# Ternary weight quantisation in an attention and feed-forward kernel: magnitude against scale minus magnitude, without a spread half scale

## What was changed

VectorE's four passes are put in another order and one of them reads other tiles. Before: mask = magnitude > half scale; times scale; minus magnitude; plus magnitude. After: scale minus magnitude; keep = magnitude > that difference; difference plus magnitude; times keep. The passes all remain 128x1024 in bf16. `keep` has a tile of its own, `w_keep`, in place of `half_b`. ScalarE spreads the scale alone, and may overwrite it after the first pass of the previous step.

```diff
--- before.py
+++ after.py
@@ -82,7 +82,7 @@
         w_abs = sb("w_abs", [P, W_COLS], BF16)
         w_q = [sb(f"w_q{i}", [P, W_COLS], BF16) for i in range(2)]
         scale_b = sb("scale_b", [P, W_COLS], BF16)
-        half_b = sb("half_b", [P, W_COLS], BF16)
+        w_keep = sb("w_keep", [P, W_COLS], BF16)
         w_sum = sb("w_sum", [P, GPS], F32)
         w_scale = sb("w_scale", [P, GPS], BF16)
         ident = sb("ident", [P, P], F32)
@@ -310,10 +310,8 @@
             def spread_scales(n):
 
                 act.wait_ge(wscale_ready, n + 1)
-                wait(act, w_step, n * 4 - 2)
+                wait(act, w_step, n * 4 - 3)
                 s = w_scale[:, :].unsqueeze(2).broadcast_to([P, GPS, GROUP])
-                nc.scalar.activation(half_b[:, :].rearrange("p (g e) -> p g e", e=GROUP), s, ACT.Copy,
-                                     scale=0.5).then_inc(wb_ready, 1)
                 nc.scalar.activation(scale_b[:, :].rearrange("p (g e) -> p g e", e=GROUP), s,
                                      ACT.Copy).then_inc(wb_ready, 1)
 
@@ -462,7 +460,7 @@
 
             def round_scales(n):
                 dve.wait_ge(wsum_ready, n + 1)
-                wait(dve, wb_ready, n * 2)
+                wait(dve, wb_ready, n)
                 nc.vector.tensor_scalar(w_scale[:, :], w_sum[:, :], 1.0 / GROUP, BF16_1E8, ALU.mult,
                                         ALU.max).then_inc(wscale_ready, 1)
 
@@ -473,24 +471,23 @@
 
 
 
+            def q_minus(n, p):
+                wait(dve, wt_done, n - 1)
+                dve.wait_ge(wb_ready, n + 1)
+                dve.wait_ge(wabs_ready, n + 1)
+                nc.vector.tensor_tensor(w_q[p][:, :], scale_b[:, :], w_abs[:, :], ALU.subtract).then_inc(w_step, 1)
+
             def q_mask(n, p):
-                wait(dve, wt_done, n - 1)
-                dve.wait_ge(wb_ready, n * 2 + 1)
-                dve.wait_ge(wabs_ready, n + 1)
-                nc.vector.tensor_tensor(w_q[p][:, :], w_abs[:, :], half_b[:, :], ALU.is_gt).then_inc(w_step, 1)
+                dve.wait_ge(w_step, n * 4 + 1)
+                nc.vector.tensor_tensor(w_keep[:, :], w_abs[:, :], w_q[p][:, :], ALU.is_gt).then_inc(w_step, 1)
+
+            def q_plus(n, p):
+                dve.wait_ge(w_step, n * 4 + 2)
+                nc.vector.tensor_tensor(w_q[p][:, :], w_q[p][:, :], w_abs[:, :], ALU.add).then_inc(w_step, 1)
 
             def q_hat(n, p):
-                dve.wait_ge(wb_ready, n * 2 + 2)
-                dve.wait_ge(w_step, n * 4 + 1)
-                nc.vector.tensor_tensor(w_q[p][:, :], w_q[p][:, :], scale_b[:, :], ALU.mult).then_inc(w_step, 1)
-
-            def q_minus(n, p):
-                dve.wait_ge(w_step, n * 4 + 2)
-                nc.vector.tensor_tensor(w_q[p][:, :], w_q[p][:, :], w_abs[:, :], ALU.subtract).then_inc(w_step, 1)
-
-            def q_plus(n, p):
                 dve.wait_ge(w_step, n * 4 + 3)
-                nc.vector.tensor_tensor(w_q[p][:, :], w_q[p][:, :], w_abs[:, :], ALU.add).then_inc(w_step, 1)
+                nc.vector.tensor_tensor(w_q[p][:, :], w_q[p][:, :], w_keep[:, :], ALU.mult).then_inc(w_step, 1)
 
             def q_sign(n, p):
                 dve.wait_ge(w_step, n * 4 + 4)
@@ -552,18 +549,18 @@
                     residual(b - 2)
                 step = not isinstance(b, int) or b >= 1
                 if step:
-                    q_mask(b - 1, 1 - p)
+                    q_minus(b - 1, 1 - p)
                 ahead = not isinstance(b, int) or b + 2 <= LAST
                 if ahead:
                     ln1_stats(b + 2, p, 16 * (half + 2))
                 if step:
-                    q_hat(b - 1, 1 - p)
+                    q_mask(b - 1, 1 - p)
                 if ln2_slot(b):
                     ln2_stats(b - LN2_AT)
                 if ahead:
                     ln1_stats_made(b + 2)
                 if step:
-                    q_minus(b - 1, 1 - p)
+                    q_plus(b - 1, 1 - p)
                 if ahead:
                     ln1_aggregate(b + 2, p)
                 if ln2_slot(b):
@@ -576,7 +573,7 @@
                 if isinstance(b, int) and b == LAST:
                     residual(b - 1)
                 if step:
-                    q_plus(b - 1, 1 - p)
+                    q_hat(b - 1, 1 - p)
                 if ln2_slot(b):
                     ln2_variance(b - LN2_AT)
                 round_scales(b)
@@ -600,11 +597,11 @@
             dve.sem_inc(h_ready, FREE)
             dve.sem_inc(hl_ready, FREE)
             n = GU_STEPS - 1
+            q_minus(n, 1)
             q_mask(n, 1)
+            q_plus(n, 1)
+            group_scales(n + 1, 0, 16 * ((n + 1) // 2 + 1))
             q_hat(n, 1)
-            q_minus(n, 1)
-            group_scales(n + 1, 0, 16 * ((n + 1) // 2 + 1))
-            q_plus(n, 1)
             round_scales(n + 1)
             q_sign(n, 1)
             magnitudes(n + 1, 0)
@@ -643,12 +640,12 @@
                             nc.vector.tensor_tensor(row(h_lo, c), h[p][:, :], row(h_hi, c).bitcast(F32),
                                                     ALU.subtract).then_inc(hl_ready, 1)
                         if first and p == 0:
+                            q_minus(n, f)
                             q_mask(n, f)
-                            q_hat(n, f)
-                            q_minus(n, f)
+                            q_plus(n, f)
                             if more:
                                 group_scales(n + 1, 1 - f, j * 16 + 16 * ((GU_STEPS + 1 + cc // 2) // 2 + 1))
-                            q_plus(n, f)
+                            q_hat(n, f)
                             if more:
                                 round_scales(n + 1)
                             else:
```

## The program it belongs to

```python
# x: 16 x 128 x 512, ctx: 16 x 128 x 512
def xattn(Q, K, V):
    x = einsum('bdn,bdm->bnm', Q, K) / sqrt(128)
    return einsum('bvn,bnm->bvm', V, sigmoid(x))

def ternary_quant(w_fp32, g=64):
    w = w_fp32.astype(bfloat16)
    w_g = w.reshape(-1, g)
    scale = clip(mean(abs(w_g), axis=-1, keepdims=True), 1e-08, None)
    q = clip(round(w_g / scale), -1, 1)
    w_hat = (q * scale).reshape(w.shape)
    return w + stop_gradient(w_hat - w)

def ffn(x, w_gate_up, w_proj):            # 4096 x 512, 512 x 2048
    gate, up = split(einsum('bsd,hd->bsh', x, ternary_quant(w_gate_up)), 2, axis=-1)
    h = silu(gate) * up
    return einsum('bsh,dh->bsd', rms_norm(h), ternary_quant(w_proj))

x = x + xattn(layernorm(x), ctx, ctx)
x = x + ffn(layernorm(x), w_gate_up, w_proj)
```

## Baseline

| | |
|---|---|
| median of 3 runs | 507.44 us (507.21 to 508.93) |
| profiled execution, its own time | 507.25 us |
| span in its profile | 505.5 us |
| busy: TensorE matmul, VectorE | 486.9 us (96%), 313.9 us (62%) |
| busy: ScalarE, GpSimd | 219.9 us (44%), 194.2 us (38%) |
| mean granted TensorE clock | 0.992 of full speed |
| spread of the half scale, ScalarE | 24 times, 25.3 us, 1053 ns each |
| chain that ended last | TensorE 81%, "issue" 7%, VectorE 7%, ScalarE 3% |

### Its profile

How to read it: one execution, slowest core, us unless ns; L and a number is a source line. 1 busy time by engine, 2 the same in 40 slices (tenths; PEclk the granted TensorE clock), 3 DMA queues, 4 the chain that set the end, 5 groups by cost and what they waited for, 6 DMA issues and landing times.

```text
span 505.5 us, 7620 instructions
## 1 busy us (share of the span) xinstructions
PE 486.9 (96%) x2218; PEld 273.3 (54%) x2218; DVE 313.9 (62%) x521; ACT 219.9 (44%) x300; POOL 194.2 (38%) x166
## 2 busy tenths in 40 slices
PE   8999999999997888799999999999999999999997
PEld 4444445455443333488544458844446884444785
DVE  4999888898789899741577761067775104545211
ACT  3777767777865764622244440034443003333100
POOL 2222212243165666552356561045565103454300
PEclk9999999999998998999999999999999999999999
DMA  7444444432121221001000000100000000000011
GB/s 183 108 86 114 112 84 114 90 73 38 24 41 21 30 33 21 0 22 41 22 0 0 0 0 22 41 21 0 0 0 0 24 38 23 0 0 0 0 43 41
DMA packets 12432, 19.08 MB, mean 38 GB/s; under 512 B 1152, under 2 KB 5248, under 8 KB 12416
## 3 DMA queue, kind: packets, MB, share of 16 engines
q0 software_dynamic: 5504, 6.29, 8.4%
q1 hardware_dynamic: 6912, 12.59, 7.5%
HBM read 20.97 MB, written 4.19 MB: 50 GB/s over the span
## 4 chain that ended last, share of the span: by engine, by line
PE 81%; issue 7%; DVE 7%; ACT 3%; DMA 1%; POOL 1%; DVEq 0%; ACTq 0%; POOLq 0%
PE pair L782 33%; PE acc L803 23%; PE pair L702 10%; PE acc L718 10%; DVE w_q L480 3%; ACT half_b L315 1%; PE acc L693 1%; PE w_bank L710 1%; PE x_bank L728 1%; DVE w_q L485 1%; DVE h L633 1%; PE acc L745 1%; ACT silu L395 1%; DMA w_in<-w_proj 1%; PE w_bank L816 1%
## 5 line engine op out<-in xcount | busy, mean ns | idle before, releaser
L782 PE MATMUL pair<-x2T,WT 128*128 128x512 f16 (+1 forms) x1024 | 226.9, 382 | 0.0
L782 PEld LDWEIGHTS pair<-x2T,WT 128*128 x1024 | 100.2, 99 | 119.5 <-issue 4.7
L273 POOL TENSOR_TENSOR sq_acc<-sq_acc,silu 128x512 f32<-128x512 f32 x64 | 99.2, 1549 | 127.9 <-ACT silu L395 127.9
L803 PE MATMUL acc<-WpT,h_hi 128*128 128x512 f32 x256 | 101.1, 395 | 0.0
L803 PE MATMUL acc<-WpT,h_lo 128*128 128x512 f32 x256 | 99.8, 390 | 0.0
L633 DVE TENSOR_TENSOR h<-silu,pair 128x512 f32<-128x512 f32 x64 | 43.9, 686 | 52.5 <-PE pair L782 46.8
L395 ACT ACTIVATE silu<-h 128x512 f32<-128x512 f32 x64 | 40.3, 629 | 82.9 <-DVE h L633 82.9
L380 ACT ACTIVATE silu<-pair 128x512 f32<-128x512 f32 x64 | 37.9, 591 | 77.0 <-PE pair L782 77.0
L718 PE MATMUL acc<-scores,VT 128*128 128x512 f32 x128 | 58.4, 599 | 0.4 <-DVE X L454 0.4
L702 PE MATMUL pair<-C,normed 128*128 128x512 f32 x128 | 57.7, 593 | 0.0
L676 DVE SCALAR_TENSOR_TENSOR X<-acc,inv_rms,X 128x512 f32<-128x512 f32 (+1 forms) x16 | 12.0, 751 | 71.7 <-PE acc L803 66.7
(11 more groups left out here) (60 smaller groups left out, 419.5 us busy)
## 6 DMA issues: line engine op xcount, KB each, us to landing
X<-x SPq DMA_DIRECT2D x16, 256.0 KB, 2.9
C<-ctx SPq DMA_DIRECT2D x16, 256.0 KB, 2.7
w_in<-w_gate_up POOLq DMA_DIRECT2D x16, 256.0 KB, 3.9
out<-X SPq DMA_DIRECT2D x16, 256.0 KB, 2.0
w_in<-w_proj POOLq DMA_DIRECT2D x8, 256.0 KB, 4.0
```

Source lines behind the costliest of these rows:

```text
L273: nc.gpsimd.tensor_tensor(sq_acc[:, :], sq_acc[:, :], silu[cc % 2][:, :], ALU.add).then_inc(acc_ready, 1)
L782: last = nc.tensor.matmul(pair[p][:, side, :], w[:, k * P:(k + 1) * P], rows, start=(k == 0 and part == 0), stop=(k == KD - 1 and part == 1))
L803: last = nc.tensor.matmul(acc[u % 2][:, :], rows[:, c, u * P:(u + 1) * P], WpT[:, c, :], start=(c == 0 and part == 0), stop=(c == HC - 1 a ...
```

## A guess before measuring

The prediction took TensorE to bound attention and VectorE's chain of dependent steps the first feed-forward block; about 0.95 us more in each of six steps, 5.7 us less a little, gave 512.6 us, range 506.5 to 516.5.

## Measured

New time over old: 1.0123, so slower.

The changed kernel takes 513.65 us (median of 4 runs, 512.89 to 514.37) against 507.63 us of the kernel before in the same comparison: ratio 1.0123, interval 1.0104 to 1.0141, so 6.0 us slower. The range of 506.5 to 516.5 us holds it, and the direction is the one forecast.

A forecast was written before the change was run, and what follows sets the result against it.

The forecast's parts named there:

- Nothing is gained in attention: Attention: TensorE sets the pace, busy 30.00 of 30 us at full clock, so a shorter ScalarE step gives nothing.
- No pass and no wait leaves VectorE's ring: First feed-forward block, 9.7 us step: four same-size VectorE passes and the first's wait stay; only a 1.04 us ScalarE spread leaves.
- h_hi comes forward by 0.95 us and h_lo goes in ahead of the second pass: First feed-forward block: the cast moves from 158.36 to 157.4 us, GpSimd's subtraction from 159.18 to about 158.25, before VectorE's second pass.
- Second and third pass take 3.3 us together: VectorE, each of the six steps: GpSimd's subtraction and sum delay these two passes, 3.3 us in place of 0.7 + 1.64.
- Six steps, 5.7 us, less a little: First feed-forward block: about 0.95 us more per step, 5.7 us over six, slightly less as first and last steps stay unchanged.
- its pattern: End of the stage, kernel before: two VectorE passes in a row take 1.67 and 1.63 us, expected for second and third pass.
- The other side: VectorE keeps its turn and the kernel takes 501.7 us: VectorE runs three passes while GpSimd waits; third falls from 1.64 to 0.69 us, saving 5.7 us; faster by over 0.5%: 0.10.

## Review

### Why the prediction was right

The main cause of the measured outcome: the change takes one spread of 1.04 us off ScalarE ahead of the cast h_hi, and GpSimd's subtraction h_lo, which waits for that cast, is thereby issued ahead of VectorE's second quantisation pass in place of behind it. VectorE and GpSimd do not run these operations side by side, and the second pass went from 0.69 to 1.64 us in six steps of the first feed-forward block, 5.7 us in all. The ring through VectorE (product, spread, four passes, group sums, rounding, next product) sets the pace there: each step grew from 9.72 to 10.65 us. With the time of the spread given back to ScalarE as a spread that nobody reads the changed kernel took 507.65 us against 507.21 before; with the spread left out of the old kernel, the old passes kept, it took 513.89.

- **Nothing is gained in attention.** Right: TensorE is busy for 30.00 of 30 us there before and after, though ScalarE's busy time in that stretch fell from 21.02 to 17.35 us.
- **No pass and no wait leaves VectorE's ring.** Right: the four passes have the same size, and the first waits for the first spread as before (1.8 us of idle time in six steps in both kernels). The spread that left was the second of the two.
- **h_hi comes forward by 0.95 us and h_lo goes in ahead of the second pass.** Right. Counted from the product, h_hi begins at 1.72 us in place of 2.66, so 0.94 earlier. Counted from the start of the first pass, which itself came 0.09 us nearer to the product, h_hi begins at 0.78 us in place of 1.63 and h_lo at 1.66 in place of 2.45; the second pass is issued at 2.30 in place of 2.19.
- **Second and third pass take 3.3 us together.** Measured 1.64 + 1.64 = 3.28, before 0.69 + 1.64. The first pass stayed at 2.16 us. The forecast also had the reason for the third pass: before, it waited for h_lo, and now it waits for GpSimd's sum of squares behind it. That sum used to run beside the group sums, which take 1.21 us with or without it. The count fits: from the product to the group sums it takes 4.56 us with no GpSimd operation behind the first pass (GpSimd held back), 5.51 with one (the kernel before) and 6.47 with two (the kernel after), 0.95 us for each.
- **Six steps, 5.7 us, less a little.** The six steps grew by 5.61 us (58.31 to 63.92), 0.935 us each. The "little" that was taken off to reach 512.6 had no ground: the forecast took it off because the first and last steps should not change, but these were not among the six. The time came out at 6.0 us above before, where 5.2 was forecast. The last step had no loss (9.46 us before, 9.38 after), but not because it stayed as it was. The two long passes that the forecast read there as its pattern are the fourth pass and the setting of the sign (1.67 and 1.63 us); after, they are the third and fourth (1.64 and 1.67 us), and the sign takes 0.69, so one turn moved and the number of long passes did not. The rest, 0.59 us in the profiled pair, was there before the six steps began and is not shown to belong to the change.
- **The other side: VectorE keeps its turn and the kernel takes 501.7 us.** It did not happen. In each of the six steps h_lo was issued about 0.6 us before the first pass ended and went in ahead of the second pass. Even with GpSimd told to wait until VectorE's third pass was done, the kernel took 509.39 us: both passes were 0.69 us, but the fourth pass and the rounding behind them lost 1.35 us of the 1.9 that had been won. As far as that run stands for this rival, its price was too optimistic, for it moved GpSimd's work without asking what it would meet next.

That the cost is that of a turn, and not of the time by which ScalarE is done earlier, shows where 0.61 of the 1.04 us were given back: h_lo was issued 0.08 to 0.19 us before the second pass, the six steps took 64.16 us against 63.92 with none given back, and the kernel took 514.57 us. Before the change h_lo was 0.16 to 0.35 us behind the start of that pass. The Trainium skill, page "SBUF — State Buffer", section "SBUF: two separate sides", says that VectorE and GpSimd share a pair of ports under "an exclusive lock, not a bandwidth split", and that of a VectorE operation with two inputs in SBUF and a GpSimd operation that reads SBUF, whichever starts first has it for the whole instruction. The durations of the passes, which have two such inputs, agree: a pass takes 0.69 us when it is issued first with GpSimd idle (158.92 us in the kernel before), and in the kernel after the second pass, issued at 160.48 us, ended at 162.12, 0.56 us behind the end of h_lo at 161.56.

### What to carry to other kernels

Taking work off an engine with idle time can slow a kernel: ask what its next instruction releases, and on whose turn that lands. Where VectorE sets the pace and GpSimd works beside it, read each VectorE pass against its own shortest duration; a pass at 1.64 us among equals at 0.69 is waiting though it counts as busy. Then count the operations of the other engine that stand in the ring, and look for a place where they cost nothing, such as beside the group sums here. A turn moves whole, so look for margins of a few tenths of a microsecond between the two engines' issues (0.16 to 0.35 us here), and price a reordering by everything that the moved operation will meet next.

### What the runs showed of the hardware

- The turn does not always alternate. In the kernel before, VectorE's first pass was issued at 156.73 us, while GpSimd ran h_lo until 157.11; GpSimd's next operation went first (157.06, 1.26 us long), and the pass ended only at 158.89. Its third pass, issued 1.05 us before GpSimd's next operation, went ahead of it, and that operation took 1.71 us. What decides was not tried.
- A tiny operation can wait as long as a large one: with GpSimd held back, the rounding of the scales, 128x16, took 1.23 us behind GpSimd's sum in place of 0.16, so 1.07 us longer, where a pass behind such an operation takes 0.95 us longer.
- The group sums, a reduction of 128x1024 in bf16, did not wait: in the kernel before they took 1.21 us (161.21 to 162.42) while GpSimd ran its sum to 162.41, and in the kernel after 1.21 us with GpSimd idle (from 163.71). Nor did they hold GpSimd up: with GpSimd held back, h_lo was issued 0.28 us behind their start and took 1.26 us.
